# A four-layer gated stack on one core: L2's first scores in two parts, a narrower causal mask, dummy matmuls in two prologues, and L2's FFN quantiser spread over three engines

## What was changed

- L2 attention, scores: the mask matmul covers the 128 own-token columns alone (2 x 128 a bank where it was 2 x 205). The key matmul of each row group becomes two, context keys (2 x 77) and own keys (2 x 128), in the order context of both groups, own of both groups.
- L2 and L3 attention: in the first group's projections TensorE gets dummy matmuls of 512 columns into a PSUM tile that is not yet in use, ahead of the waits. In L3 the wait for the constants moves behind the transposition of x.
- L2 FFN: both clips to -128..127 go (the values that they bound are at most 127 by construction); the rounding of the hidden values goes from VectorE to ScalarE, the normalisation from VectorE to GpSimd, whose loop is written out.

```diff
--- before.py
+++ after.py
@@ -86,6 +86,19 @@
         part(i, turns - 1, False)
     for i in range(lag * (lanes - 1)):
         part(i, turns, False)
+
+
+def unrolled(eng, turns, lanes, places, steps):
+    lag = places // lanes
+    for i in range(places + min(steps), places * (turns + 1) + lag * (lanes - 1)):
+        turn, i = i // places - 1, i % places
+        for l in sorted(range(lanes), key=lambda l: (i - lag * l) % places):
+            place = (i - lag * l) % places
+            own_turn = turn if i >= lag * l else turn - 1
+            if place in steps and 0 <= own_turn < turns:
+                steps[place](own_turn, l)
+            if place - places in steps and 0 <= own_turn + 1 < turns:
+                steps[place - places](own_turn + 1, l)
 
 
 PHASES = range(8)
@@ -1263,7 +1276,13 @@
                                    start=True, stop=True)
                 mm.then_inc(s.front_w, 1)
 
+            def keep_warm(times):
+                for _ in range(times):
+                    pe.matmul(t_ps[:, 0, :], m.identb[:], m.maskneg[:, 0:512], start=True, stop=True)
+
             def project(job, n):
+                if n == 0:
+                    keep_warm({"xt": 14, "kca": 8}.get(job, 3))
                 if job == "xt":
                     transpose_x(n)
                 elif job in ("kxa", "kxb"):
@@ -1286,13 +1305,15 @@
                     pe.wait_ge(s.front_r, front_at[("qb", n)] + 1)
                 if 4 * b + u:
                     pe.wait_ge(s.mx, 4 * b + u)
+                out = [s_ps[:, k, 0:2 * SK].rearrange("p (j n) -> p j n", n=SK) for k in range(2)]
                 for k in range(2):
-                    pe.matmul(s_ps[:, k, 0:2 * SK], m.identb[:], m.causal[:].unsqueeze(1).broadcast_to([S, PAIR, SK]),
+                    pe.matmul(out[k][:, :, SC:SK], m.identb[:], m.causal[:, SC:SK].unsqueeze(1).broadcast_to([S, PAIR, S]),
                               start=True, stop=False)
-                for k in range(2):
-                    row = slice(32 * (2 * half + k), 32 * (2 * half + k) + 32)
-                    mm = pe.matmul(s_ps[:, k, 0:2 * SK], qt[n % 2][row, st, l, :], km[n % 2][row, l, st, :, :],
-                                   start=False, stop=True)
+                for part, last in ((slice(0, SC), False), (slice(SC, SK), True)):
+                    for k in range(2):
+                        row = slice(32 * (2 * half + k), 32 * (2 * half + k) + 32)
+                        mm = pe.matmul(out[k][:, :, part], qt[n % 2][row, st, l, :], km[n % 2][row, l, st, :, part],
+                                       start=False, stop=last)
                 mm.then_inc(s.s_ps, 1)
 
             def transpose_low(b):
@@ -1693,11 +1714,16 @@
 
         @block.tensor
         def _(pe):
+            def keep_warm(times):
+                for _ in range(times):
+                    pe.matmul(t_ps[:, 0, :], m.identb[:], m.maskneg[:, 0:512], start=True, stop=True)
+
+            keep_warm(4)
             pe.wait_ge(s.bv, 1)
             pe.matmul(tail[:, 0:D], bv_all[:], m.wo3[:], start=True, stop=False)
             pe.matmul(tail[:, 0:D], m.ones_row[:], m.rows[:, m.row_bo3, :], start=False, stop=True
                       ).then_inc(s.tail_w, 1)
-            pe.wait_ge(s.const, 44)
+            keep_warm(8)
 
             def front_free(what):
                 if front_at[what]:
@@ -1711,6 +1737,9 @@
                 mm.then_inc(s.front_w, 1)
 
             def project_k(n, st):
+                if n == 0 and st == 0:
+                    keep_warm(12)
+                    pe.wait_ge(s.const, 44)
                 front_free((("ka", "kb")[st], n))
                 cols = slice(GROUP * SC * n, GROUP * SC * (n + 1))
                 pe.matmul(front[:, 0:GROUP * SC], wk[:, st, :], m.ct[:, cols], start=True, stop=False)
@@ -1718,10 +1747,14 @@
                           ).then_inc(s.front_w, 1)
 
             def project_q(n, st):
+                if n == 0:
+                    keep_warm(3)
                 front_free((("qa", "qb")[st], n))
                 pe.matmul(front[:], wq[:, st, :], xt[n % 2][:], start=True, stop=True).then_inc(s.front_w, 1)
 
             def project_v(n):
+                if n == 0:
+                    keep_warm(3)
                 front_free(("v", n))
                 for l in range(GROUP):
                     b = GROUP * n + l
@@ -2078,7 +2111,7 @@
     PLACES = 16
     ROUND = 1.5 * 2 ** 23
     s = semaphores(nc, ctx, "f2", "lr wsum wsum_ps wmean wclip wscale wr1 wr2 wq wg stats mv var_eps rstd xn mx clip rcp qs dq xa "
-                   "xb xq xt_ps xt gu_ps sg h hmx hclip hrcp hqs hdq ha hb hq ht_ps ht y_ps x")
+                   "xq xt_ps xt gu_ps sg h hmx hclip hrcp hqs hdq ha hq ht_ps ht y_ps x")
 
     def nth(turn, lane):
         return turn * LANES + lane + 1
@@ -2094,7 +2127,7 @@
         wsum, wmean, wscale = sb("wsum", [128, 3]), sb("wmean", [128, 3]), sb("wscale", [128, 3])
         wdg = sb("wdg", [128, 1])
         ones = sb("ones", [128, 128])
-        less_round = sb("less_round", [128, 1])
+        less_round, plus_round = sb("less_round", [128, 1]), sb("plus_round", [128, 1])
         lane = [Names(
             stats=sb(f"stats{l}", [S, 6]), mv=sb(f"mv{l}", [S, 2]), var_eps=sb(f"var{l}", [S, 1]),
             rstd=sb(f"rstd{l}", [S, 1]), xn=sb(f"xn{l}", [S, D]), mx=sb(f"mx{l}", [S, 2]), clip=sb(f"clip{l}", [S, 2]),
@@ -2144,12 +2177,17 @@
         @block.scalar
         def _(act):
             def integers_x(t, l):
-                act.wait_ge(s.xb, nth(t, l))
-                act.activation(lane[l].xq[:], lane[l].xn[:], ACT.Identity, bias=less_round[:]).then_inc(s.xq, 1)
+                act.wait_ge(s.xa, nth(t, l))
+                act.activation(lane[l].xq[:], lane[l].xa[:], ACT.Identity, bias=less_round[:]).then_inc(s.xq, 1)
+
+            def round_h(t, l):
+                act.wait_ge(s.hqs, nth(t, l))
+                act.activation(lane[l].sg[:], lane[l].h[:], ACT.Identity, bias=plus_round[:], scale=lane[l].qs[:, 1:2]
+                               ).then_inc(s.ha, 1)
 
             def integers_h(t, l):
-                act.wait_ge(s.hb, nth(t, l))
-                act.activation(lane[l].hq[:], lane[l].h[:], ACT.Identity, bias=less_round[:]).then_inc(s.hq, 1)
+                act.wait_ge(s.ha, nth(t, l))
+                act.activation(lane[l].hq[:], lane[l].sg[:], ACT.Identity, bias=less_round[:]).then_inc(s.hq, 1)
 
             def copy_xt(t, l):
                 act.wait_ge(s.xt_ps, nth(t, l))
@@ -2164,20 +2202,26 @@
                 act.wait_ge(s.ht_ps, nth(t, l))
                 act.copy(lane[l].ht[:], ps_b[l][:, 0:FC * S].rearrange("p (c n) -> p c n", c=FC)).then_inc(s.ht, 1)
 
-            act.wait_ge(s.lr, 1)
+            act.wait_ge(s.lr, 2)
             staggered(act, TURNS, LANES, PLACES, {
-                -1: integers_x, 0: copy_xt, 1: silu, 8: integers_h, 9: copy_ht})
+                -1: integers_x, 0: copy_xt, 1: silu, 7: round_h, 8: integers_h, 9: copy_ht})
 
         @block.gpsimd
         def _(pool):
             pool.memset(less_round[:], -ROUND).then_inc(s.lr, 1)
+            pool.memset(plus_round[:], ROUND).then_inc(s.lr, 1)
             pool.memset(ones[:], 1.0).then_inc(s.wsum, 1)
 
             def root_ln(t, l):
                 pool.wait_ge(s.var_eps, nth(t, l))
                 inverse_root(pool, lane[l].rstd[:], lane[l].var_eps[:], m, s.rstd)
 
-            staggered(pool, TURNS, LANES, PLACES, {-7: root_ln})
+            def normalise(t, l):
+                pool.wait_ge(s.rstd, nth(t, l))
+                pool.tensor_scalar(lane[l].xn[:], m.x[:, bass.ds((t * LANES + l) * D, D)], lane[l].mv[:, 0:1],
+                                  lane[l].rstd[:], ALU.subtract, ALU.mult).then_inc(s.xn, 1)
+
+            unrolled(pool, TURNS, LANES, PLACES, {-7: root_ln, -6: normalise})
 
         @block.vector
         def _(dve):
@@ -2202,11 +2246,6 @@
             def stats(t, l):
                 token_stats(dve, m, s, lane[l], t * LANES + l, nth(t, l))
 
-            def normalise(t, l):
-                dve.wait_ge(s.rstd, nth(t, l))
-                dve.tensor_scalar(lane[l].xn[:], m.x[:, bass.ds((t * LANES + l) * D, D)], lane[l].mv[:, 0:1],
-                                  lane[l].rstd[:], ALU.subtract, ALU.mult).then_inc(s.xn, 1)
-
 
             def maximum(t, l):
                 dve.wait_ge(s.xn, nth(t, l))
@@ -2230,11 +2269,6 @@
                 dve.wait_ge(s.qs, nth(t, l))
                 dve.tensor_scalar(lane[l].xa[:], lane[l].xn[:], lane[l].qs[:, 0:1], ROUND, ALU.mult, ALU.add
                                   ).then_inc(s.xa, 1)
-
-            def clip_x(t, l):
-                dve.wait_ge(s.xa, nth(t, l))
-                dve.tensor_scalar(lane[l].xn[:], lane[l].xa[:], ROUND - 128, ROUND + 127, ALU.max, ALU.min
-                                  ).then_inc(s.xb, 1)
 
             def hidden(t, l):
                 dve.wait_ge(s.dq, nth(t, l))
@@ -2259,16 +2293,6 @@
```

(14 more changed lines are left out.)

## The program it belongs to

```python
def _act_quant(x):
    scale = 127.0 / jnp.clip(jnp.max(jnp.abs(x), axis=-1, keepdims=True), 1e-05)
    xq = jnp.clip(jnp.round(x * scale), -128.0, 127.0) / scale
    return x + jax.lax.stop_gradient(xq - x)

def _bitlinear(x, w):
    return jnp.einsum('bsi,oi->bso', _act_quant(x), _weight_quant(w))
```

## Where the time went without the edit

| | |
|---|---|
| time, median of 3 | 2908.97 us |
| profiled execution | 2918.4 us, span 2916.7 us |
| mean granted TensorE clock | 0.904 |
| PE busy | 2441.4 us (84%) |
| DVE busy | 1632.1 us (56%) |
| ACT busy | 1255.0 us (43%) |
| POOL busy | 568.2 us (19%) |

### Profiler output for the unedited kernel

The page is one execution under the profiler, slowest core; times in us unless marked ns, Lnnn a source line. Parts: engine busy times, 40 slices in busy tenths (PEclk is TensorE's granted clock), DMA queues, the critical chain, the costliest instruction groups (busy, mean ns, idle before and its releaser), DMA issues. The chain is left out here.

```text
span 2916.7 us, 49063 instructions
## 1 busy us (share of the span) xinstructions
PE 2441.4 (84%) x18594; PEld 1694.0 (58%) x18594; DVE 1632.1 (56%) x4551; ACT 1255.0 (43%) x2498; POOL 568.2 (19%) x682
## 2 busy tenths in 40 slices
PE   5999999499899998998899996999999454888461
PEld 2777777477778777777566663455555122556341
DVE  4999999545455444547656653444543794454401
ACT  3676676345554555436323321333333452444130
POOL 2444444000000000002000003322221114210324
PEclk9999999799999999999999996899999555999576
DMA  2000000200000000001000000000000002000122
GB/s 80 4 3 2 3 3 1 96 1 0 0 0 0 0 0 0 0 11 51 1 1 1 0 1 11 1 2 1 2 2 2 1 0 65 2 2 2 42 63 69
DMA packets 36031, 38.23 MB, mean 13 GB/s; under 512 B 5488, under 2 KB 29872, under 8 KB 35248
## 3 DMA queue, kind: packets, MB, share of 16 engines
q1 hardware_dynamic: 28160, 23.34, 2.5%
q10 hardware_dynamic: 5680, 8.75, 1.0%
q0 software_dynamic: 2048, 4.20, 0.5%
HBM read 27.88 MB, written 8.39 MB: 12 GB/s over the span
## 5 line engine op out<-in xcount | busy, mean ns | idle before, releaser
L133 POOL TENSOR_TENSOR f_rstd<-f_var,minus_half 128x1 f32<-128x1 f32 (+1 forms) x136 | 79.2, 600 | 1045.8 <-DVE f_var L115 820.3
L1574 DVE TENSOR_REDUCE a_low<-a_s 128x4 f32<-128x820 f32 x128 | 129.5, 1011 | 243.9 <-PE a_s L1294 243.9
L755 DVE SCALAR_TENSOR_TENSOR f_hh<-f_ps,f_bu,f_hg 128x256 f32<-128x256 f32 x256 | 111.3, 479 | 166.6 <-ACT f_hg L639 166.6
L639 ACT ACTIVATE f_hg<-f_ps,f_bg 128x256 f32<-128x256 f32 x256 | 106.9, 471 | 206.8 <-PE f_ps L581 206.7
L1049 ACT ACTIVATE f_silu<-f_up 128x512 f32<-128x512 f32 x128 | 76.4, 597 | 237.4 <-PE f_up L997 237.2
L1125 DVE TENSOR_TENSOR f_hid<-f_silu,f_up 128x512 f32<-128x512 f32 x128 | 87.8, 687 | 117.0 <-ACT f_silu L1049 110.0
L590 PE MATMUL f_ps<-f_hh,f_wd 128*128 128x256 f32 x512 | 133.0, 382 | 16.4 <-DVE f_hh L755 16.4
L996 PE MATMUL f_up<-f_xt,f1w_w 128*128 128x512 f32 x256 | 135.8, 613 | 8.7 <-DVE f_hid L1125 8.6
L1006 PEld LDWEIGHTS f_y<-f1w_w,f_hid 128*128 128x128 f32 x1024 | 123.1, 192 | 26.8 <-issue 26.8
L581 PE MATMUL f_ps<-f_sl_all,f_wg 128*128 128x256 f32 x512 | 133.1, 382 | 5.8 <-ACT f_t_all L635 5.8
L997 PE MATMUL f_up<-f_xt,f1w_w 128*128 128x512 f32 x256 | 133.4, 603 | 0.0
(11 more groups left out here) (448 smaller groups left out, 6016.3 us busy)
## 6 DMA issues: line engine op xcount, KB each, us to landing
f1w_w<-in_L_ffn_W ACTq DMA_DIRECT2D x3, 1024.0 KB, 8.5
a_c<-in_ctx SPq DMA_DIRECT2D x64, 38.5 KB
f_wg<-in_L_ffn_Wg SPq DMA_DIRECT2D x1, 2048.0 KB, 9.6
f_wu<-in_L_ffn_Wu SPq DMA_DIRECT2D x1, 2048.0 KB, 14.0
f3w_w<-in_L_ffn_w ACTq DMA_DIRECT2D x1, 2048.0 KB, 8.0
f_rows_in<-f_zeros SPq DMA_DIRECT2D x4, 512.0 KB, 4.0
f_rows<-f_rows_in SPq DMA_DIRECT2D x8, 256.0 KB, 4.9
f_rows_out<-f_rows SPq DMA_DIRECT2D x8, 256.0 KB, 2.3
```

The lines of the kernel that those rows point to most:

```text
L133: pool.tensor_tensor(out, in_, m.minus_half[0:in_.shape[0], 0:n], ALU.pow).then_inc(done, 1)
L639: ge = act.activation(hg[e % 2][:, c, :], gate_ps[e % 2][:, c, :], ACT.Gelu, bias=bg[:, e, c:c + 1])
L755: mul = dve.scalar_tensor_tensor(hh[k][:, c, :], up_ps[k][:, c, :], bu[:, e, c:c + 1], hg[k][:, c, :], ALU.add, ALU.mult)
L1574: dve.tensor_reduce(low_g, s_ps[:, :, 0:2 * SK].rearrange("p g (j n) -> p g j n", j=PAIR), AX.X, ALU.max, negate=True).then_inc(s.mx, 1)
```

## Timing with the edit

The kernel now needs 1.6% less time.

The changed kernel takes 2864.32 us (median of 4, 2862.03 to 2868.88) beside 2909.26 us of the kernel before (2908.95 to 2913.53). The ratio is 0.9844, 95% interval 0.9827 to 0.9861.

A forecast was written before the change was run, and what follows sets the result against it. TensorE was taken to bound steady L2 attention and VectorE L2's FFN. Savings of 17 + 5 + 23 + 6 + 14 = 65 us, less 3 for waits elsewhere, gave 2847 us, range 2822 to 2872.

The forecast's parts named there:

- a clock that rises late: L2 and L3 attention prologues: likeliest partial miss, the granted clock rises late despite dummies, about 2865 us; no chance given.
- L2's FFN: L2 FFN: VectorE loses four operations a batch, ScalarE limits at 4.1 us instead of 4.54; 14 us saved over 32 batches.
- Clock at the start of L2 attention: L2 attention's start: dummy matmuls raise the clock from 0.50 in the prologue; 20 us saved in batches, 3 in the prologue.
- That 20: L2 attention's first 40 us of batches, nearly all TensorE, take little over half at the raised clock: 20 us saved.
- Narrow mask in the steady batches: Steady L2 attention: mask from 410 to 256 columns saves 0.13 to 0.17 us a unit, 128 units, about 17 us.
- no other engine matters there: Steady L2 attention: TensorE sets the pace and no other engine is near its limit, behind the mask's 17 us.
- Key matmuls in two parts: L2 attention scores: row groups overlap over a shorter end piece, against twice the weight loads; 5 us saved, zero no surprise.
- L3's prologue: L3 attention's start: dummy matmuls raise the clock there too; 6 us saved, as its slow start is shorter than L2's.
- The 3 us taken off beforehand: Whole kernel: 3 us taken off the 65 us sum of savings for waits that open elsewhere.

The follow-up runs named there:

- the first trace of the kernel before: The kernel before, unchanged, in the profiled execution shown ahead of the prediction: 2918.4 us, 9 us above the median of its kernel.

## Review

### Why the prediction was right, and where its terms were off

The forecast was 2847 us with a range of 2822 to 2872; 2864.32 us lies in it, 17 us above the middle and 8 below the upper end. The time went from 2909.26 to 2864.32 us, 44.9 us less. The kernel is faster because four stretches got shorter; between a trace of the kernel before and one of the changed kernel they are L2's FFN by 17.7 us (ScalarE sets its pace instead of VectorE, 3.99 us a batch where it was 4.53), the start of L2 attention by 14.8 us (half clock for 20 us in all where it was 72), the later batches of L2 attention by 11.2 us (a narrower mask), and L3's attention by 6.0 us (dummy matmuls). That the dummy matmuls, the narrower mask and the engine of the rounding have these effects is shown by taking each back alone; the two clips and the normalisation were not put back. The direction and three of the mechanisms were right. The saving forecast for the split of the key matmuls was not there, and the clock did not stay up. The forecast had put a time of about 2865 us to a clock that rises late. That the measured time falls on it is in part luck: the clock rose in time and fell back, and the other terms were off both ways.

**L2's FFN, forecast 14 us, measured 17.7 us.** The step was: VectorE loses four operations a batch, ScalarE becomes the limit at 4.1 us a batch. The trace shows 3.99 us, down from 4.53 (silu to silu), and ScalarE without a wait for VectorE. That ScalarE is the limit is shown by the kernel with the rounding of the hidden values back on VectorE: its batch takes 3.59 us and the kernel 2851.55 us, 12.8 us less than the changed one. The term was too small because I swapped a wait of 1.13 us for an operation of 0.7 us as if they added up end to end. ScalarE's rows around the added operation (the copy before, which integers_x, the subtraction that ends the rounding of x, followed at 2341.98 us; then the changed kernel's three):

```profile
2340.27 0.58 ACT L2165 COPY f_ht<-f_ps 128x512 bf16<-128x512 bf16 x1
```
```profile
2300.10 0.58 ACT L2203 COPY f_ht<-f_ps 128x512 bf16<-128x512 bf16 x1
2300.57 0.82 ACT L2185 ACTIVATE f_sg<-f_h,f_plus_round,f_qs 128x512 f32<-128x512 f32 x1
2301.28 0.40 ACT L2181 ACTIVATE f_xq<-f_xa,f_less_round 128x128 bf16<-128x128 f32 x1
```

The added operation lasts 0.82 us, but each follower starts 0.11 us before its predecessor ends: from the copy ahead of the gap to integers_x it was 2341.98 - 2340.27 = 1.71 us and is 2301.28 - 2300.10 = 1.18 us. That takes 0.53 us from a batch, where the forecast had 0.43; another 1 us or so comes from the first two batches, which are shorter by more than the others. The Trainium skill, "ScalarE: Activation LUTs", section "What ACT_TABLE_LOAD costs", prices each [128,1] pointer operand of an ACTIVATE at about 93 ns. The trace agrees: with bias and scale as pointers the 512-column ACTIVATE takes 0.82 us, with the bias alone 0.72 us (that one writes bf16 and not f32).

**Clock at the start of L2 attention, forecast 23 us, measured 14.8 us with a part of the mask's in it.** The step was: dummies in the prologue bring the granted clock to full before the first batch, which saves 3 us in the prologue and 20 us in the batches behind it. They do, but not for good. In the changed kernel the clock falls back for 10.2 and 6.8 us in the first batch. Rows of TensorE there (mask matmuls, and one of the second scores):

```profile
1790.83 0.40 PE L1310 MATMUL a_s<-causal,identb 128*128 128x256 bf16 x2 [1.12 <-DVE a_low L1595]
1793.33 0.38 PE L1310 MATMUL a_s<-causal,identb 128*128 128x256 bf16 x2 [1.21 <-DVE a_low L1595]
1795.71 0.61 PE L1310 MATMUL a_s<-causal,identb 128*128 128x256 bf16 x2 [0.30 <-DVE a_low L1595]
1808.54 2.09 PE L1350 MATMUL a_t<-a_qm,a_km 32*128 32x128 f32 x32 [2.17 <-ACT a_ptc L1448]
1810.57 0.61 PE L1310 MATMUL a_s<-causal,identb 128*128 128x256 bf16 x2
1817.67 0.39 PE L1310 MATMUL a_s<-causal,identb 128*128 128x256 bf16 x2
```

A pair of mask matmuls takes 0.38 to 0.40 us at full clock and 0.61 at half. Ahead of the first fall stand two waits for VectorE's maximum between score units (1.12 and 1.21 us, no dummies there), ahead of the second a wait of 2.17 us for ScalarE. That these waits brought the clock down was not tried; with the full-width mask the same two waits (1.12 and 1.21 us) stand around the start of 34 us at half clock, so they alone don't set how long it lasts. From ScalarE's first copy of x to the first mask matmul the prologue took 25.0 us and takes 18.8, which is 6.2 us saved where 3 were forecast; the rest of the first batch took 50.2 us and takes 41.6, which is 8.6 us where 20 were forecast. That 20 is the mis-sized term.

Without any dummies the kernel takes 2883.0 us, 18.7 us more than the changed one; 13.3 us of that are this stretch (73.7 us against 60.4), the other 5.8 us are L3. The dummies and the narrow mask help each other here. The stretch takes 75.2 us in the kernel before, 67.5 with the dummies and the wide mask, 73.7 with the narrow mask and no dummies, and 60.4 with both: the dummies are worth 7.7 us beside the wide mask and 13.3 beside the narrow one. Each of the two kernels in between was traced once.

**Narrow mask in the steady batches, forecast 17 us, measured 11.2 us (12.6 against the first trace of the kernel before).** The matmuls shrank as forecast: 0.32 us a unit instead of 0.44, which times 128 units is 15 us. With the mask alone wide again a group of four batches takes 56.1 us, as in the kernel before (56.0), and 54.5 in the changed one: the gain is the mask's. But it is 1.5 us a group and not 16 x 0.12 = 1.9 us. The step that failed is that no other engine matters there. Once a group the value matmuls wait for GpSimd to zero the acausal part of the exponentials, late because it first normalises the next group's tokens; that wait grew from 1.27 to 1.50 us. These lines show it (TensorE before, TensorE changed, GpSimd changed):

```profile
2063.99 0.64 PE L1346 MATMUL a_tail<-a_ptc,a_vc 128*32 128x128 f32 x16 [1.27 <-issue]
```
```profile
2038.80 0.64 PE L1367 MATMUL a_tail<-a_ptc,a_vc 128*32 128x128 f32 x16 [1.50 <-issue]
```
```profile
2031.82 3.13 POOL L1498 TENSOR_SCALAR a_xn<-x_res,a_mv,a_rstd 128x128 f32<-128x128 f32 x4
2034.92 1.68 POOL L1506 TENSOR_TENSOR x_res<-x_res,a_out_bias 128x128 f32<-128x128 f32 x4
2036.56 2.14 POOL L1554 TENSOR_SCALAR_AFFINE_SELECT a_ptx<-a_ptx 128x1024 f32<-128x1024 f32 x2
```

The view names no releaser ("issue"). That it is GpSimd is read from the program's order, in which the value matmuls wait for the zeroing, and from the times: the zeroing ends at 2036.56 + 2.14 = 2038.70 us and the value matmuls start at 2038.80, and in the kernel before they start 0.10 us behind its end too. It was not tried alone. It is about half of the lost 0.4 us a group; the other half is open.

**Key matmuls in two parts, forecast 5 us with zero held possible, measured none.** Eight matmuls of 154 and 256 columns take 0.89 us from start to start, as four of 410 did (the forecast's 0.96 us is their busy time). With the mask wide again and the keys still split, a group of four batches takes 56.1 us, against 56.0 before. The booked saving at the end of each piece does not show, nor does a price for twice the weight loads.

**L3's prologue, forecast 6 us, measured 6.0 us**, of which 5.8 us went again when the dummies were taken out. Two traces of kernels that are alike in L3 differ by 1.8 us in this stretch, so the hit to 0.1 us is luck.

The terms were booked at 65 us and measured at 49.7: 8.2 too much at the start of L2 attention, 10.8 too much for the mask and the split, 3.7 too little in the FFN. The 3 us taken off beforehand and 1.9 us of other stretches bring the miss to 10.4 us. The remaining 6.7 of the 17 us are between the traces, which differ by 51.6 us, and the medians, which differ by 44.9: both profiled executions of the kernel before took longer than its median, by 9 and 4 us. Where its quicker ones save that stays open.

### What to carry to other kernels

When work moves off a full engine, follow the chain of the engine that takes it, start to start and not by durations; the better split of the work may be to move less (2851.55 us with one operation less moved, 2864.32 with it). Columns of a mask that only write zeros cost time like the others (two matmuls of 410 columns 0.44 us, of 256 columns 0.32), and cutting them saves that difference, less what later waits take back. Dummy matmuls in the waits of a prologue can be worth more than the arithmetic cut in the steady state (18.7 us in two prologues here, against some 12). Look at the granted clock behind them too: here it fell back for 17 us in the first batch, where waits were left open.

### What the runs showed of the hardware that I had not expected

- Two row groups of 32 rows in f32: four matmuls of 410 columns and eight of 154 and 256 take the same 0.89 us, in spite of twice the weight loads (full clock).
- The granted clock depended on small things at a stage's start. With the dummies and the narrow mask TensorE had 17 us at half clock in the first batch, in two traces alike; with the dummies and the wide mask, 34 us in one piece, in one trace. Both had the same waits of 1.12 and 1.21 us between the first score units.
- TensorE can be nearly full at half clock and stay there: 17.45 of 20 us busy from 1800 us on and 18.92 of the next 20, all at 0.50, in the kernel before.
